# One core, four attention and feed-forward layers: reordering the first feed-forward, widening the second, moving transposes in the third

**Profiler page.** How to read it: one execution, slowest core, us unless ns; L and a number is a source line. 1 busy time by engine, 2 the same in 40 slices (tenths; PEclk the granted TensorE clock), 3 DMA queues, 4 the chain that set the end, 5 groups by cost and what they waited for, 6 DMA issues and landing times.

```text
span 685.3 us, 10107 instructions
## 1 busy us (share of the span) xinstructions
PE 614.1 (90%) x3382; PEld 439.2 (64%) x3402; DVE 499.5 (73%) x882; ACT 341.0 (50%) x551; POOL 294.8 (43%) x261
## 2 busy tenths in 40 slices
PE   4998998998889999999999999997998776789776
PEld 3557765554568888888888888884455432567453
DVE  6998767998594666656565757566889798864796
ACT  3864354887532334333333333332676648634674
POOL 4001323333434666566565666653233356410254
PEclk9999999999998999999999999999999999999999
DMA  8810004400305333434333333200200000000001
GB/s 285 318 67 32 0 1 144 192 1 3 107 4 204 109 130 119 140 118 147 127 114 130 107 130 107 84 1 13 80 1 2 1 1 0 1 1 1 0 16 46
DMA packets 26936, 52.89 MB, mean 77 GB/s; under 512 B 3106, under 2 KB 15732, under 8 KB 26516
## 3 DMA queue, kind: packets, MB, share of 16 engines
q1 hardware_dynamic: 26900, 52.43, 22.4%
HBM read 49.66 MB, written 2.76 MB: 76 GB/s over the span
## 4 chain that ended last, share of the span: by engine, by line
PE 58%; DVE 17%; ACT 8%; issue 3%; POOL 2%; ACTq 0%; DVEq 0%; POOLq 0%
PE ps L2038 26%; PE ps L2047 13%; PE ps L1938 3%; ACT EX L945 3%; DVE EX L1380 2%; PE ps L1897 2%; DVE MX L1377 2%; ACT PT L941 2%; PE ps L1884 2%; PE ps L1779 2%; DVE T L1725 1%; PE ps L1959 1%; PE ps L1791 1%; PE ps L2149 1%; PE ps L2189 1%
## 5 line engine op out<-in xcount | busy, mean ns | idle before, releaser
L732 POOL TENSOR_TENSOR HE<-HE,CE 128x512 f32<-128x512 f32 x64 | 103.8, 1622 | 104.7 <-DVE HE L1493 98.5
L971 ACT ACTIVATE SGE<-ps 128x512 f32<-128x512 f32 x68 | 40.7, 598 | 161.1 <-PE ps L2038 161.1
L1493 DVE TENSOR_TENSOR HE<-SGE,ps 128x512 f32<-128x512 f32 x68 | 46.4, 682 | 85.9 <-ACT SGE L971 85.8
L2038 PE MATMUL ps<-LH,WH 128*128 128x512 f32 x272 | 84.7, 393 | 0.0
L2038 PE MATMUL ps<-LL,WH 128*128 128x512 f32 x272 | 84.2, 391 | 0.0
L2038 PE MATMUL ps<-LH,WL 128*128 128x512 f32 x272 | 84.1, 391 | 0.0
L1499 DVE TENSOR_TENSOR HLE<-HE,HHE 128x512 fp32r<-128x512 f32 x64 | 50.5, 789 | 14.8 <-ACT HHE L978 14.8
L2038 PEld LDWEIGHTS ps<-LH,WH 128*128 128x128 f32 x272 | 51.5, 190 | 10.8
L2038 PEld LDWEIGHTS ps<-LL,WH 128*128 128x128 f32 x272 | 51.5, 189 | 10.9
L2038 PEld LDWEIGHTS ps<-LH,WL 128*128 128x128 f32 x272 | 51.3, 189 | 10.7
L735 POOL TENSOR_TENSOR WL<-RAWE,WH 128x768 fp32r<-128x768 f32 x30 | 56.4, 1880 | 0.0
(11 more groups left out here) (331 smaller groups left out, 1272.6 us busy)
## 6 DMA issues: line engine op xcount, KB each, us to landing
CE<-comb SPq DMA_DIRECT2D x32, 512.0 KB, 4.0
RAWE<-in_moe SPq DMA_DIRECT2D x34, 384.0 KB, 4.4
W2F<-in_w SPq DMA_DIRECT2D x1, 3072.0 KB, 13.6
W2S<-in_w SPq DMA_DIRECT2D x8, 384.0 KB, 4.7
RAWGU<-in_wgu SPq DMA_DIRECT2D x1, 1408.0 KB, 6.4
X<-in_x SPq DMA_DIRECT2D x2, 512.0 KB, 3.9
CTXT<-in_ctxT SPq DMA_DIRECT2D x1, 1024.0 KB, 5.1
CTX<-in_ctx SPq DMA_DIRECT2D x1, 1024.0 KB, 8.5
```

The costliest lines, as they stand in the source:

```text
L732: nc.gpsimd.tensor_tensor(HE[:, g], HE[:, g], CE[:, slot, g * NB:(g + 1) * NB], ALU.mult).then_inc(ce_done, 1)
L1493: nc.vector.tensor_tensor(HE[:, q], SGE[:, q], ps[:, 2 * q + 1, :], ALU.mult).then_inc(up_done, 1)
L2038: last = nc.tensor.matmul(ps[:, 2 * q + m, :], w[:, slot, (2 * m + k) * P:(2 * m + k + 1) * P], x[:, k, g * NB:(g + 1) * NB], start=n == 0 ...
```

**Starting point.**

| | before |
|---|---|
| median of 3 runs | 685.86 us (684.93 to 687.94) |
| profiled execution | 687.01 us, span 685.3 us |
| PE busy | 614.1 us (90%) |
| DVE busy | 499.5 us (73%) |
| ACT busy | 341.0 us (50%) |
| POOL busy | 294.8 us (43%) |
| share of the chain: PE / DVE / ACT / POOL / issue | 58% / 17% / 8% / 2% / 3% |
| granted clock of PE, mean | 0.988 |

**Task.**

```python
x = x + jnp.tanh(g_xattn[0]) * _L0_xattn_ref(8, 128, 256, L0_xattn_time_decay, L0_xattn_time_first, _layernorm(x, axis=-1), ctx_2048)
x = x + jnp.tanh(g_ffn[0]) * _L0_ffn_ref(_layernorm(x, axis=-1), ...)      # 704 hidden: down(silu(gate(x)) * up(x))
x = x + jnp.tanh(g_xattn[1]) * _L1_xattn_ref(_layernorm(x, axis=-1), ctx_2048, ctx_2048)   # 16 heads, causal
x = x + jnp.tanh(g_ffn[1]) * _L1_ffn_ref(_layernorm(x, axis=-1), ...)      # 32 experts, 6 chosen, and a shared one
x = x + jnp.tanh(g_xattn[2]) * _L2_xattn_ref(_layernorm(x, axis=-1), ctx_2048, ...)         # int8 projections
x = x + jnp.tanh(g_ffn[2]) * _L2_ffn_ref(_layernorm(x, axis=-1), ...)      # 1024 hidden, ternary weights, rms norm
x = x + jnp.tanh(g_xattn[3]) * _L3_xattn_ref(_layernorm(x, axis=-1), ...)
x = x + jnp.tanh(g_ffn[3]) * _L3_ffn_ref(_layernorm(x, axis=-1), ...)      # 704 hidden, int8 weights
```

**Change tried.** First feed-forward: the y updates of x use four PSUM banks, the norm's halves are separate on DVE and the split of the second half comes behind the third chunk; the SiLU table is loaded earlier; the weight groups are put in another order, with the query, projection and down groups at the end of this stage and in the first steps of the attention, and the gate and up groups of the third feed-forward after its last step; the second down runs in pieces, and the first half of the next norm is transposed ahead of its last two batches. The load of the second feed-forward's weights is issued ahead of the store of the scales. Second feed-forward: one SiLU and one product of 1024 columns for each batch. Third: the transposes of the second half come after the gates of batch 2, without the filler multiplications. Blank lines are left out.

```diff
-SPLITS = {1: (0, 1, 6, 7), 3: (0, 1, 2, 3), 6: (0, 1, 4, 5)}
+SPLITS = {1: (6, 7, 0, 1), 3: (0, 1, 2, 3), 6: (0, 1, 4, 5)}
 H3_SLOTS = 3
...
         rb = Region(after_v1)
+        HF = rb.put("HF", [P, 2, NB], F32)
+        SG = rb.put("SG", [P, 2, NB], F32)
         HH = rb.put("HH", [P, NH0, NB], F32R)
         HL = rb.put("HL", [P, NH0, NB], F32R)
-        HF = rb.put("HF", [P, 2, NB], F32)
-        SG = rb.put("SG", [P, 2, NB], F32)
         TMPB = rb.put("TMPB", [P, 2, C], F32)
...
             groups = []
-            for k in range(KC):
-                for t0 in range(0, NT3, 4):
-                    ts = range(t0, min(t0 + 4, NT3))
-                    srcs = [(RAWGU[:, t, k * P:(k + 1) * P], P) for t in ts]
-                    groups.append((srcs, WGUT[:, k, t0 * P:(ts[-1] + 1) * P], P))
             for n, dst in ((0, WQT), (2, WPT)):
...
                     groups.append((srcs, WDT[0:rows, cs[0]:cs[-1] + 1, :].rearrange("p c n -> p (c n)"), rows))
+            for k in range(KC):
+                for t0 in range(0, NT3, 4):
+                    ts = range(t0, min(t0 + 4, NT3))
+                    srcs = [(RAWGU[:, t, k * P:(k + 1) * P], P) for t in ts]
+                    groups.append((srcs, WGUT[:, k, t0 * P:(ts[-1] + 1) * P], P))
             return groups
...
         GU_GROUPS = KC * ((NT3 + 3) // 4)
+        QD_GROUPS = len(WGROUPS) - GU_GROUPS
+        WEIGHT_BANKS = (0, 1, 4, 5, 6, 7, 0, 1, 2, 3, 0, 1)
+        Y_BANKS = (2, 3, 0, 1)
...
+            sp.wait_ge(x_new, 2 * B)
+            sp.wait_ge(wT_ready, QD_GROUPS)
+            load(W2F[:], d["w2"].rearrange("m p n -> p m n"), w2f_loaded)
...
-            sp.wait_ge(x_new, 2 * B)
-            sp.wait_ge(wT_ready, len(WGROUPS))
-            load(W2F[:], d["w2"].rearrange("m p n -> p m n"), w2f_loaded)
             for j in range(4):
...
             rstd(2, (0,))
-            pool.wait_ge(x_new, 2 * B)
-            head_keys(0, CTXT, range(1))
+            pool.wait_ge(f0_lo, 2 * NH0)
+            head_keys(0, CTXT, range(2))
             rstd(2, (1,))
-            pool.wait_ge(ln_ready, 3 * B)
-            head_keys(0, CTXT, range(1, 2 * B))
+            head_keys(0, CTXT, range(2, 2 * B))
...
+            nc.scalar.preload_act_table_set("silu_and_others")
             pair_folded(0)
...
             pair_folded(1)
-            split_hi(1, SECOND_HALF)
-            nc.scalar.preload_act_table_set("silu_and_others")
-            act.wait_ge(fold_stored, 2 * 16)
-            def weights_back(first, end, bank):
...
+            def weights_back(first, end):
...
+                act.wait_ge(fold_stored, 2 * 16)
                 for n in range(first, end):
                     srcs, dst, rows = WGROUPS[n]
-                    act.wait_ge(wT_psum, n + 1)
-                    nc.scalar.activation(dst, ps[0:rows, bank + n % 2, 0:len(srcs) * P], ACT.Copy, bias=-MAGIC).then_inc(wT_ready, 1)
+                    act.wait_ge(wT_psum, n + 1 + (n >= QD_GROUPS))
+                    nc.scalar.activation(dst, ps[0:rows, WEIGHT_BANKS[n], 0:len(srcs) * P], ACT.Copy, bias=-MAGIC).then_inc(wT_ready, 1)
...
                         nc.scalar.activation(SG[0:r_, i % 2, :], ps[0:r_, 2 + i % 2, :], ACT.Silu, scale=SG0[0:r_, c:c + 1]).then_inc(f0_silu, 1)
-                    if g and c == 1:
-                        weights_back(0, GU_GROUPS, 6)
                     if c:
...
                         nc.scalar.activation(HH[0:r_, c - 1, :], HF[0:r_, (i - 1) % 2, :], ACT.Copy).then_inc(f0_hi, 1)
-            weights_back(GU_GROUPS, len(WGROUPS), 0)
-            act.wait_ge(wT_psum, len(WGROUPS) + 1)
-            nc.scalar.activation(SWT[:], ps[0:SCALE_COLS, 4, 0:P], ACT.Copy).then_inc(scales_ready, 1)
...
-            def copy_ln(n):
...
-                for j in range(PAIRS):
+                    if g == 0 and c == 2:
+                        split_hi(1, SECOND_HALF)
+            nc.scalar.preload_act_table_set("natural_log_exp_and_others")
+            weights_back(0, 2)
...
+            def copy_ln(n, pairs, bank):
...
+                for j in pairs:
                     act.wait_ge(lnT_psum, PAIRS * n + j + 1)
                     nc.scalar.activation(LT[:, :, 2 * j * P:(2 * j + 2) * P].rearrange("p k (b t) -> p k b t", b=2),
-                                         ps[:, 6 + j % 2, :].rearrange("p (b k t) -> p k b t", b=2, k=KC), ACT.Copy).then_inc(lnT_done, 1)
+                                         ps[:, bank + j % 2, :].rearrange("p (b k t) -> p k b t", b=2, k=KC), ACT.Copy).then_inc(lnT_done, 1)
...
                                              ps[:, 4:6, :].rearrange("p b n -> p (b n)"), ACT.Copy).then_inc(at_evac, 1)
+                    if s == 1 and a == 0:
+                        copy_ln(2, SECOND_HALF, 6)
                     if s < 2 * B:
...
-            copy_ln(2)
-            attention_exp(0, lambda b: DH ** -0.5, sum_w2)
+            def weights_and_sums(s):
...
+                sum_w2(s)
+                if s == 2 * B:
+                    weights_back(QD_GROUPS, QD_GROUPS + 1)
+                if s == 2 * B + 1:
+                    weights_back(QD_GROUPS + 1, QD_GROUPS + 3)
...
+            copy_ln(2, FIRST_HALF, 2)
+            weights_back(2, QD_GROUPS)
+            act.wait_ge(wT_psum, QD_GROUPS + 1)
+            nc.scalar.activation(SWT[:], ps[0:SCALE_COLS, 4, 0:P], ACT.Copy).then_inc(scales_ready, 1)
+            attention_exp(0, lambda b: DH ** -0.5, weights_and_sums)
+            weights_back(QD_GROUPS + 3, QD_GROUPS + 4)
...
                 weights_hi(j, 16, None)
+            weights_back(QD_GROUPS + 4, len(WGROUPS))
             split_hi(3, FIRST_HALF)
...
                 bank = 4 + 2 * (b % 2)
-                act.wait_ge(f2_h, 2 * (b + 1))
+                act.wait_ge(f2_h, b + 1)
                 if b == 0:
...
                     act.wait_ge(f2_scales, b // PAIRS + 1)
-                for j in range(2) if b < B else ():
-                    i = 2 * b + j
-                    act.wait_ge(f2_psum, i + 1)
-                    if i >= 2:
-                        act.wait_ge(f2_h, i - 1)
-                    nc.scalar.activation(S2[:, j, :], ps[:, 2 * j, :], ACT.Silu, scale=GSC[:, b:b + 1]).then_inc(f2_silu, 1)
+                if b < B:
+                    act.wait_ge(f2_psum, 2 * b + 1)
+                    if b:
+                        act.wait_ge(f2_h, b)
+                    nc.scalar.activation(S2[:].rearrange("p j n -> p (j n)"), ps[:, 0:2, :].rearrange("p a n -> p (a n)"), ACT.Silu,
+                                         scale=GSC[:, b:b + 1]).then_inc(f2_silu, 1)
                 if b:
...
                     round_ln7(1)
+                if b == 1:
                     integers_l7(SECOND_HALF, 6)
...
-            def split_lo(n):
...
-                for j in range(PAIRS):
+            def split_lo(n, pairs=range(PAIRS)):
...
+                for j in pairs:
                     dve.wait_ge(lnT_hi, list(SPLITS).index(n) * PAIRS + j + 1)
...
             dve.wait_ge(gates_ready, 2)
-            for b in range(B):
+            def add_y(b):
...
                 dve.wait_ge(y_psum, b + 1)
-                update(0, b, ps[:, 2 + b % 2, 0:C], TG[:, 0:1])
-            last_moments(1)
...
-            layer_norm(1)
-            split_lo(1)
+                nc.vector.scalar_tensor_tensor(X[:, b, :], ps[:, Y_BANKS[b % 4], 0:C], TG[:, 0:1], X[:, b, :],
+                                               ALU.mult, ALU.add).then_inc(x_new, 1)
...
+            for s in range(PAIRS + 2):
+                if s < PAIRS:
+                    add_y(s)
+                if 1 <= s <= PAIRS:
+                    stats(1, s - 1)
+                if s >= 2:
+                    aggregate(1, s - 2)
+            for b in range(PAIRS, B):
+                add_y(b)
+            layer_norm(1, halves=(0,))
+            stats(1, 4)
+            stats(1, 5)
+            split_lo(1, FIRST_HALF)
+            stats(1, 6)
+            stats(1, 7)
+            for b in range(PAIRS, B):
+                aggregate(1, b)
...
-                for b in range(g * 4, g * 4 + 4):
-                    dve.wait_ge(f0_down, b + 1)
-                    if b >= 2:
-                        dve.wait_ge(x_new, B + b - 1)
-                    nc.vector.tensor_tensor(TMPB[:, b % 2, :], ps[:, 6 + b % 2, 0:C], SD0[:], ALU.mult).then_inc(f0_scaled, 1)
-                    if b >= 1:
+                first = g * PAIRS
+                for s in range(PAIRS + 1):
+                    b = first + s
+                    if s < PAIRS:
+                        dve.wait_ge(f0_down, b + 1)
+                        if b >= 2:
+                            dve.wait_ge(x_new, B + b - 1)
+                        nc.vector.tensor_tensor(TMPB[:, b % 2, :], ps[:, 6 + b % 2, 0:C], SD0[:], ALU.mult).then_inc(f0_scaled, 1)
+                    if s:
                         dve.wait_ge(f0_scaled, b)
```

(174 more changed lines are left out.)

**Estimate beforehand.** The prediction took different engines to bound the three stages, TensorE and VectorE taking turns in the first feed-forward. It summed 3 + 5 - 1 + 1.5 + 1.3 to about 11 us, predicting 675 us, range 669.5 to 681 us.

**Outcome.** Faster: a run takes 0.78% less time than it did.

The changed kernel takes 679.84 us (median of 7 runs, 678.54 to 681.94); the kernel before took 685.75 us beside it (7 runs, 684.01 to 687.94). The ratio is 0.9922 with a 95% interval of 0.9906 to 0.9938: 5.3 us faster by the ratio, 5.9 us by the medians. The forecast of 675 us expected 10.9 us.

The account below looks back on a forecast made before the run.

Parts of the forecast that it names:

- Gates and first down: First feed-forward: first down ends as before, near 85.2 us, and 4.0 us of weight transposes leave the path; 3 us gained.
- The start of the gates: First feed-forward: gate matrices need only the first half of the rows, starting near 59 instead of 61.33 us; about 2 us.
- The attention's start: Second down half overlaps the gates' tail, first scores need half the rows, less 1.4 us of norm; 5 us gained.
- The table load: First attention: the table load before the first exponential goes, counted within the 5 us gained there, without its own size.
- The moved weight groups: Around the attention's end: the weight groups moved there were expected to cost about 1 us.
- The wide second feed-forward: Second feed-forward: one wide product of about 1.25 us replaces two of about 0.7, 0.2 us per chunk; 1.5 us gained.
- The third feed-forward: Third feed-forward: the second gate's SiLU no longer waits for the transposes and their copies; 1.3 us gained.

**Why the forecast of 11 us came to 5 to 6.**

The main cause of the measured gain is the start of the first attention on half of its norm, with the second down partly hidden. In the profiles the time from the last gate product to the first row maximum fell from 15.5 to 10.7 us. With the first feed-forward and the attention's start changed, and nothing else, the kernel took 681.57 us, 3.9 us less than before, though its gates ended 0.9 us later. With the second half of that norm put back ahead of the attention in the changed kernel, and nothing else, it took 687.11 us and the whole gain was gone (ratio 1.0003 to the kernel before), which is more than the start had won. How the gain divides between the half norm and the hidden down was not tried. The second cause is the wide second feed-forward: alone on the kernel before it brought 2.7 us (682.52 us; interval of the ratio 0.9936 to 0.9985). The rest of the forecast was not there: the gates and the first down gained nothing, and the third feed-forward, alone, cost 2.0 us. Part of the 11 was never there to be gained: the forecast's terms, 3 + 5 - 1 + 1.5 + 1.3, add up to 9.8 us, about 676 us, and not to 11. The terms one by one:

- **Gates and first down, forecast 3 us: nothing, the step that failed.** It had the gates start about 2 us earlier and let the work added on VectorE use up only that, so that the first down would end "where it ended, near 85.2 us", with the weight transposes behind it, 4.0 us, a gain. The down ended at 88.64 us. The two weight reductions, 1.21 and 1.61 us, had been seen ahead of the updates that free the down's banks, but were priced too low. VectorE was busy without a break from 80 to 84 us; PE waited 2.50 us for the update and then ran at 0.57 of its clock. The last gate product came 0.3 us later than before. This wasn't a matter of order inside the stretch: with the updates ahead of the reductions the down didn't stall, PE waited 3.65 us one stage later, and the kernel took 682.44 us. With the two reductions ahead of the first gates, where VectorE waits, the last gate product came 3.1 us earlier than with the change and 2.8 us earlier than before it, and the kernel took 676.47 us: the 3 us of this term were there to be had. Between these two runs, whose gates began alike (61.80 and 61.73 us), the last gate product moved by 4.2 us: 2.8 us are the reductions, and the rest lies where PE's clock was 0.57 in the first of them and 1.00 in the second (92 to 96 us). VectorE, not PE, bounds this stretch in the changed kernel, and PE's clock behind the waits adds to it.
- **The start of the gates, within that term: 61.33 to about 59 us was forecast, 60.94 came.** PE had stood idle for 2.72 us, and the norm's eight transposes, 1.76 us, and the folded pair, 2.96 us, ran at the lower clock, 0.50 from 58 to 60 us. At full clock they had taken 1.04 and 1.89 us before; these 1.8 us are nearly the whole miss. The Trainium skill, "TensorE: Matmul & The Clock Gate", section "What's actually happening", says that the lower of the two rates, 1.2 GHz, is the default and that activity releases the throttle; the 0.50 behind the idle time agrees.
- **The attention's start, forecast 5 us: about 4.** Counted from the last gate product, the kernel had gained 4.8 us by the first row maximum and 4.1 by the sixteenth: the 2.10 us of norm between two steps is paid there, as forecast in kind (1.4 was put down for it). The half norm's place weighs more than its length: with the whole norm ahead of the attention, PE ran out of work for 5.68 us and the first steps went at half its clock.
- **The table load, named as a gain in that term.** It stood at 114.82 us ahead of the first exponential, 1.28 us, and now stands at 99.38 us, behind ACT's last split of the gates. What moving it won was not tried by itself. The Trainium skill, "ScalarE: Activation LUTs", section "What ACT_TABLE_LOAD costs", gives about 1283 ns for it; both loads agree.
- **The moved weight groups, forecast to cost 1 us: no cost seen.** From the last row maximum to the first expert product the profiled kernel gained 1.0 us. Before, the transposes of the next norm ran at 0.50 to 0.81 of the clock and took 2.42 us for sixteen; with weight transposes among them the clock stayed at 1.00. That this is the reason is read from two profiles, and was not tried by itself.
- **The wide second feed-forward, forecast 1.5 us: 2.5 to 2.8 came.** The stage went from 24.9 to 22.4 us alone and to 22.1 in the whole change. The forecast counted the shorter product (1.28 us for 1.41 or 1.61), and left out that every second maximum had waited 0.28 us for ACT, a wait that is gone with the one wide product.
- **The third feed-forward, forecast 1.3 us: 0.2 in the profile, and alone a loss of 2.0 (687.78 us).** The second SiLU indeed no longer waits, but the moved copies (1.09 us) now stand ahead of the rounding of the first hidden batch on ACT, and PE waits 1.51 us for that with the fourth gates behind it. The wait changed its place. And the fillers that were taken out had kept PE busy: without them it stood idle for 2.72 us and then, in three of five profiles with this part, worked at a lower clock, for 1.0 to 1.2 us more.

Summed by profile: -0.3 + 4.1 + 1.0 + 2.8 + 0.2 is 7.8 us, as far as the two profiled executions lie apart; the lower clock under the key matrices took 1.7 us, and the experts' stage, which the change doesn't touch, came out as much shorter. The medians say 5.9, the ratio 5.3: the profiled execution of before was a long one of its kind, that of the changed kernel a short one. That the time still lies between 669.5 and 681 us is in part luck: the second feed-forward and the moved weights did better than forecast and made up for some of what failed.

**What to carry to other kernels.**

When work is taken off one engine's path and hidden "in the gaps", add up what the engine that gets the work has to do in that stretch: here 2.8 us of reductions cost over 3 us in the stretch that VectorE fills, and nothing that the trace shows some 20 us earlier, where it waited (its first product still waited 0.39 us for ACT behind them). Reordering such work within the full stretch only moves the wait; look for the nearest stretch where that engine idles. And where TensorE waits on others, price the gap twice, once as time and once as the clock behind it: putting the half norm, 2.81 us, back ahead of the attention cost 5.6 to 7.3 us.

**What the hardware showed that was not expected.**

The granted clock fell to the lower level, 0.50, behind idle times of PE as short as 2.50 us (first down), 2.72 us (first gates; third feed-forward alone) and 5.68 us (the whole norm ahead of the attention: 0.50 from 118 to 124 us). At the lower level eight transposes took 1.92 us instead of 1.04, eight key matrices 5.37 instead of 3.67; the key matrices had only waits of 0.95 and 0.78 us ahead of them, and behind the same two waits the clock stayed at 1.00 with two reductions moved ahead of the first gates (3.67 us). It doesn't fall each time: behind the same 2.7 us ahead of the third gates it stayed at 1.00 in the profiled execution of the whole change and fell to 0.50 in that of the third feed-forward's part alone. So one profile of a kernel with such a gap doesn't price it. The runs of one kernel spread by 2 to 5 us; how much of that is the clock was not tried.
